# Moving a layer's experts into the block of its attention

**Profile.** The page is one execution under the profiler, slowest core; times in us unless marked ns, Lnnn a source line. Parts: engine busy times, 40 slices in busy tenths (PEclk is TensorE's granted clock), DMA queues, the critical chain, the costliest instruction groups (busy, mean ns, idle before and its releaser), DMA issues. The chain is left out here.

```text
span 938.2 us, 18738 instructions; the slowest of 8 cores (913.8 to 938.2 us)
## 1 busy us (share of the span) xinstructions
PE 825.3 (88%) x7029; PEld 486.3 (52%) x7029; DVE 623.7 (66%) x1085; ACT 584.0 (62%) x1143; POOL 177.8 (19%) x366
## 2 busy tenths in 40 slices
PE   4799999999963788999999999999569947999957
PEld 2453333333341264666666666666437735777745
DVE  3578887888357385677788878883235745888834
ACT  4658777777843545677788888877423533555422
POOL 1540000000000300000011001101001035878500
PEclk9899999999986665788999999999958978999959
DMA  2213344553002557566787788763000022122100
GB/s 69 78 52 96 118 121 123 164 151 93 14 1 104 182 156 203 188 217 221 245 270 232 224 272 271 226 195 88 1 23 9 25 72 62 56 61 61 29 1 6
DMA packets 117105, 112.06 MB, mean 119 GB/s; under 512 B 20617, under 2 KB 104633, under 8 KB 117017
## 3 DMA queue, kind: packets, MB, share of 16 engines
q1 hardware_dynamic: 112873, 109.58, 38.5%
q10 hardware_dynamic: 4144, 1.30, 0.6%
HBM read 64.56 MB, written 45.91 MB: 118 GB/s over the span
## 5 line engine op out<-in xcount | busy, mean ns | idle before, releaser
L1242 DVE TENSOR_REDUCE l_att_negmax<-psum 128x1 f32<-128x1024 f32 x128 | 156.7, 1225 | 46.3 <-PE psum L1150 46.1
L1298 ACT ACTIVATE l_att_probsT<-psum 128x512 f32<-128x512 f32 x256 | 148.8, 597 | 39.7 <-PE psum L1172 38.0
L690 DVE TENSOR_REDUCE l_att_negmax<-psum 128x1 f32<-128x1024 f32 x128 | 156.8, 1225 | 4.4
L688 DVE TENSOR_TENSOR psum<-psum,l_att_bias 128x256 f32<-128x256 f32 (+1 forms) x128 | 52.4, 410 | 84.2 <-PE psum L529 83.5
L762 ACT ACTIVATE l_att_probsT<-psum 128x512 f32<-128x512 f32 x156 | 93.1, 600 | 21.3 <-PE psum L550 17.9
L1172 PE MATMUL psum<-l_att_qb,l_att_kb 75*128 75x512 bf16 x256 | 97.5, 384 | 0.5 <-ACT l_att_probsT L1298 0.3
L1188 PE MATMUL psum<-l_att_probsT,l_att_v 128*32 128x256 f32 x1024 | 81.6, 391 | 0.3 <-issue 0.2
L1150 PE MATMUL psum<-l_att_ka,l_att_qa 72*128 72x512 bf16 x256 | 76.5, 380 | 0.6 <-ACT l_h L975 0.6
L545 PE MATMUL psum<-ident,l_att_windows 128*128 128x128 f32 x352 | 70.8, 292 | 1.6 <-ACT l_att_probsT L762 0.5
L2483 ACT ACTIVATE l_probs<-psum,l_negmax 128x1024 f32<-128x1024 f32 x32 | 35.6, 1114 | 58.0 <-DVE l_negmax L2366 58.0
L774 ACT ACTIVATE l_att_windows<-psum,l_att_negmax 128x256 f32<-128x256 f32 (+1 forms) x128 | 58.8, 460 | 11.5 <-DVE l_att_negmax L690 11.5
(11 more groups left out here) (404 smaller groups left out, 1581.4 us busy)
## 6 DMA issues: line engine op xcount, KB each, us to landing
l_bias_scratch<-l_att_bias_rows SPq DMA_DIRECT2D x16, 1024.0 KB, 9.1
l_att_bias<-l_bias_scratch SPq DMA_DIRECT2D x16, 1024.0 KB, 10.0
l_band_scratch<-l_att_windows SPq DMA_DIRECT2D x32, 512.0 KB, 5.1
l_att_band<-l_band_scratch SPq DMA_DIRECT2D x16, 1024.0 KB, 7.4
l_bias_scratch<-l_fill SPq DMA_DIRECT2D x8, 384.0 KB
l_band_scratch<-l_fill SPq DMA_DIRECT2D x8, 384.0 KB
l_att_qa<-l_q_dram SPq DMA_DIRECT2D x16, 144.0 KB
l_att_ka<-l_k_dram SPq DMA_DIRECT2D x16, 144.0 KB
```

What stands on the lines that cost most here:

```text
L690: nc.vector.tensor_reduce(negmax[head % 2][:, u:u + 1], flat, AX.X, ALU.max, negate=True).then_inc(maxed, 1)
L1242: nc.vector.tensor_reduce(negmax[j][:, u:u + 1], score_bank[s % 2].rearrange("p a n -> p (a n)"), AX.X, ALU.max, negate=True).then_inc(max ...
L1298: nc.scalar.activation(probsT[s % NP][:, h * CH:(h + 1) * CH], turned_bank[h], ACT.Exp).then_inc(probs_ready[h], 1)
```

**Timings so far.**

| | us |
|---|---|
| median of 3 runs | 939.24 (938.11 to 942.31) |
| the profiled execution's own time | 940.04 |
| its span on the slowest core (core 4) | 938.2 |
| spans of the other cores | 913.8 to 934.8 |
| third layer's attention and gate in the trace, from | 690 |
| handoff to the last attention | 751 to 781 |
| loop of 32 score tiles, steady part | 781 to 891 |
| projection and router | 898 to 909 |
| experts' chunks | 909 to 927 |
| contraction and end | 927 to 938.2 |

**Computes.**

```python
# third layer's net: weights are signs
w = (weights >= 0.0) * 2.0 - 1.0
y = clip(x @ w.T * scale + bias, -100, 100)

# last layer: attention with relative positions, 16 heads
attn = softmax((content + relative_shift(pos)) * scale)
s = (attn @ v) @ Wo + bo

# last layer: 8 experts, the best 2 of each token, and a shared net
scores = softmax(xn @ gate_w.T)
topk_w, topk_i = top_k(scores, 2)
combine = scatter(topk_w / (sum(topk_w) + 1e-20) * 2.5)
h = silu(xn @ w_gate[e]) * (xn @ w_up[e])
g = sum_e combine[:, e] * (h @ w_down[e]) + (silu(xn @ sw_gate) * (xn @ sw_up)) @ sw_down
out = x + s * silu(g)
```

**Modification.** The block of the last attention takes in what were the blocks behind it.

- The 14 chunks' up and gate matmuls, Silu and product, without mixing, are issued in the handoff, ahead of the first score tile. Their results stay in buffers that are free by then.
- The router's logits are made there too; its VectorE steps are spread over score tiles 4 to 16, and its exponential stands in ScalarE's stream at tile 2.
- From tile 26 on TensorE turns the mixing weights and spreads them, two chunks at a time; ScalarE copies them out of the accumulator, and GpSimd multiplies the hidden chunks with them.
- The contraction's matmuls are issued among the last heads' products and sums; the transposes, the projection and the end follow in the same block, and the output bias is folded into a part that is made before the projection ends. The store is issued in the block too.
- In the third layer VectorE adds the gate's bias, the eight matmuls of one row are gone, and the first score tile is issued ahead of the values.
- The lower two parts of the queries are made by GpSimd instead of VectorE, and the loads of the fourth head's position stacks are queued earlier.

The core of the diff (the router's steps are the former ones, cut into functions, and are left out):

```diff
-            for part, made in enumerate((q_high, q_middle, q_low)):
-                for x, dram in ((1, qv_dram), (0, q_dram)):
+            for x, dram in ((1, qv_dram), (0, q_dram)):
+                for part, made in enumerate((q_high, q_middle, q_low)):
...
+            def mix_pair(k):
+                pool.wait_ge(pair_kept, k + 1)
+                part = hidden(2 * k, pair_width(k) // NQ)
+                nc.gpsimd.tensor_tensor(part, part, mix_rows[k % 2][:, 0:pair_width(k)], ALU.mult).then_inc(pair_mixed, 1)
...
+            split_queries()
...
+                if head == HB - 2:
+                    mix_pair(0)
+                if head == HB - 1:
+                    mix_pair(1)
+                    mix_pair(2)
+            mix_pair(3)
             place_sums(HB - 1)
+            mix_pair(4)
+            mix_pair(5)
...
-                pe.wait_ge(ones_made, 1)
                 for g in range(NC):
                     for j in range(4):
                         t = 4 * g + j
-                        out = c.psum[:, 4 + g, j * P:(j + 1) * P]
-                        nc.tensor.matmul(out, c.xnT[:, t * P:(t + 1) * P], sign[:, :], start=True, stop=False)
-                        last = nc.tensor.matmul(out, ones[:, :], w["l2_bias"][0:1, :], start=False, stop=True)
+                        last = nc.tensor.matmul(c.psum[:, 4 + g, j * P:(j + 1) * P], c.xnT[:, t * P:(t + 1) * P], sign[:, :],
+                                                start=True, stop=True)
                     last.then_inc(logit_made, 1)
+                scores2(0)
                 for g in range(NC):
                     for j in range(4):
                         t = 4 * g + j
-                        last = nc.tensor.matmul(c.psum[:, 2 + g, j * P:(j + 1) * P], c.xnT[:, t * P:(t + 1) * P], w["l2_values"][:, :],
+                        last = nc.tensor.matmul(c.psum[:, 6 + g, j * P:(j + 1) * P], c.xnT[:, t * P:(t + 1) * P], w["l2_values"][:, :],
...
+            def expert(m):
+                n, wg, wu, _ = chunk(m)
+                after(pe, hidden_made, m - 1)
+                nc.tensor.matmul(expert_bank[m % 2][0:n, 0:NQ], wg, own_xnT[:, :], start=True, stop=True)
+                nc.tensor.matmul(expert_bank[m % 2][0:n, NQ:2 * NQ], wu, own_xnT[:, :], start=True, stop=True).then_inc(expert_made, 1)
...
+            def mix_pair(k):
+                if k == 0:
+                    pe.wait_ge(mix_kept, 1)
+                after(pe, pair_kept, k)
+                for m in range(2 * k, min(2 * k + 2, EK)):
+                    last = nc.tensor.matmul(mix_bank[:, m % 2 * NQ:(m % 2 + 1) * NQ], w["owner"][:, m * P:(m + 1) * P].bitcast(BF16),
+                                            mixT[:, :], start=True, stop=True)
+                last.then_inc(pair_made, 1)
+
+            def contract(chunks):
+                for m in chunks:
+                    if m < EK:
+                        pe.wait_ge(pair_mixed, m // 2 + 1)
+                    n, _, _, wd = chunk(m)
+                    for t in range(QT):
+                        last = nc.tensor.matmul(down_bank[t], hidden(m)[0:n, t * P:(t + 1) * P], wd, start=(m == EK), stop=(m == EK - 1))
+                return last
...
             pe.wait_ge(h_kept, 2)
             keys(0)
             project_values(0)
-            pe.wait_ge(turn_kept[0], NT)
-            unit(0, 0)
-            unit(0, 1)
+            pe.wait_ge(mixed2, NT)
+            expert(0)
             turn_normed(2)
-            unit(1, 0)
-            unit(1, 1)
+            expert(1)
             pe.wait_ge(h_kept, 3)
             keys(1)
+            expert(2)
             project_values(1)
-            unit(2, 0)
-            unit(2, 1)
+            route_logits()
+            expert(3)
+            for r in range(2):
+                unit(0, r)
+            expert(4)
+            expert(5)
+            for r in range(2):
+                unit(1, r)
+            for m in range(6, 9):
+                expert(m)
+            for r in range(2):
+                unit(2, r)
+            for m in range(9, FK):
+                expert(m)
             for n in range(TILES):
                 head, u = divmod(n, QT)
+                if n == 0:
+                    pe.wait_ge(hidden_made, FK - 1)
+                if n == 1:
+                    pe.wait_ge(route, 2)
+                if n == WEIGH:
+                    pe.wait_ge(hidden_made, FK)
                 scores(n, head, u)
                 if head + AHEAD < HB:
                     unit(head + AHEAD, u)
                 weighted(n)
+                if n == TURN_MIX:
+                    turn_mix()
+                if n >= FIRST_PAIR:
+                    mix_pair(n - FIRST_PAIR)
+            mix_pair(PAIRS - 1)
+            pe.wait_ge(fixed, TILES - 1)
+            head_sums(TILES)
+            weighted(TILES)
+            pe.wait_ge(probs_ready, TILES - 1)
+            contract([*range(EK, FK), *range(6)])
+            weighted(TILES + 1)
+            pe.wait_ge(head_done, HB - 2)
+            head_sums(TILES + 2)
+            weighted(TILES + 2)
+            contract(range(6, 8))
+            pe.wait_ge(head_done, HB - 1)
+            head_sums(TILES + 4)
+            contract(range(8, EK)).then_inc(down, 1)
+            pe.wait_ge(head_done, HB)
             pe.wait_ge(fixed, TILES)
-            for n in range(TILES, TILES + SUM - FOLD + 1):
-                if n > TILES and n % QT == 0:
-                    pe.wait_ge(head_done, (n - SUM) // QT)
-                head_sums(n)
-                weighted(n)
+            for x in range(QS):
+                last = nc.tensor.transpose(heads_bank[:, x * ROWS:(x + 1) * ROWS], heads_out[:, x, :], c.ident[0:ROWS, 0:ROWS])
+            last.then_inc(heads_turned, 1)
+            pe.wait_ge(heads_kept, 1)
+            for t in range(QT):
+                last = nc.tensor.matmul(final_bank[:, t * P:(t + 1) * P], headsT[:, t * P:(t + 1) * P], w["l3_o"][:, :], start=True, stop=True)
+            last.then_inc(projected, 1)
...
+            def keep_hidden(m):
+                n = chunk(m)[0]
+                dve.wait_ge(lit_made, m + 1)
+                nc.vector.tensor_tensor(hidden(m)[0:n, :], expert_bank[m % 2][0:n, NQ:2 * NQ], lit[m % 2][0:n, :], ALU.mult)\
+                    .then_inc(hidden_made, 1)
...
-                nc.vector.tensor_scalar(gate[:, 4 * g:4 * g + 4, :], c.psum[:, 4 + g, :].rearrange("p (t d) -> p t d", t=4),
-                                        MAX_VAL, -MAX_VAL, ALU.min, ALU.max).then_inc(clamped, 1)
+                part = gate[:, 4 * g:4 * g + 4, :]
+                nc.vector.tensor_tensor(part, c.psum[:, 4 + g, :].rearrange("p (t d) -> p t d", t=4), rows_bias(w["l2_bias"], 4), ALU.add)\
+                    .then_inc(logit_kept, 1)
+                dve.wait_ge(logit_kept, g + 1)
+                nc.vector.tensor_scalar(part, part, MAX_VAL, -MAX_VAL, ALU.min, ALU.max).then_inc(clamped, 1)
+            max2(0)
...
-            split_keys(0)
+            key_rest(0)
+            keep_hidden(0)
+            key_parts(0)
+            keep_hidden(1)
+            key_rest(1)
+            key_parts(1)
+            keep_hidden(2)
             add_values(0)
-            split_keys(1)
+            keep_hidden(3)
             add_values(1)
+            keep_hidden(4)
+            route_start()
+            for m in range(5, FK):
+                keep_hidden(m)
             side(0, 0)
             for n in range(TILES):
                 top(n, n % QT)
...
                     side(n + 1, (n + 1) % QT)
                 if n > 0:
                     turn(n - 1)
+                if n == 4:
+                    route_softmax()
+                if n == 6:
+                    route_compare()
+                if n == 8:
+                    route_ties()
+                if n == 10:
+                    route_rank()
+                if n == 12:
+                    route_total()
+                if n == 14:
+                    route_weights()
+                if n == 16:
+                    route_parts()
             turn(TILES - 1)
-            for n in range(TILES, TILES + SUM - FOLD + 1):
-                finish(n)
-            dve.wait_ge(head_done, HB)
+            finish(TILES)
+            finish(TILES + 2)
+            finish(TILES + 4)
+            dve.wait_ge(gated3, 1)
+            nc.vector.tensor_tensor(base3, gate3, rows_bias(w["l3_bo"], QT), ALU.mult).then_inc(base_made, 1)
+            dve.wait_ge(base_made, 1)
+            nc.vector.tensor_tensor(base3, base3, c.x[:, 0:QT, :], ALU.add).then_inc(base_made, 1)
+            dve.wait_ge(projected, 1)
+            dve.wait_ge(base_made, 2)
+            nc.vector.tensor_tensor(gate3, final_bank.rearrange("p (t d) -> p t d", t=QT), gate3, ALU.mult).then_inc(scaled3, 1)
+            dve.wait_ge(scaled3, 1)
+            nc.vector.tensor_tensor(c.x[:, 0:QT, :], gate3, base3, ALU.add).then_inc(finished, 1)
...
+            def light(m):
+                n = chunk(m)[0]
```

(125 more changed lines are left out.)

286 lines of the change are left out of this document (99 added, 187 removed).

**Predicted.** The prediction took the kernel, where changed, as bound by order, not TensorE's work: tail -32, handoff 0, loop +4, gate's bias -6, sum -34, so 905 us, between 896 and 914.

**After the run.** Run time went down by 3.9%.

The changed kernel took 901.42 us (median of 4 runs, 894.70 to 907.78), the kernel before 938.67 in the same rounds: a ratio of 0.9606, with a 95% interval of 0.950 to 0.971. Faster.

A forecast was written before the change was run, and what follows sets the result against it.

The forecast's parts named there:

- The tail: Behind the loop: of 40.2 us on the path, 6 to 7 stay, the contraction adds about 1; -32 us.
- The chunks in the handoff: Ahead of the last attention: 14 chunks, estimated at 15 to 17 us, vanish in idle TensorE time; 0, give or take 4.
- The wait at the second score tile: Wait for the fourth head's position stacks: 10 of about 18 us of idle TensorE, loads now earlier; no own term.
- The loop: Last attention's score tiles, TensorE-bound: about 3 us of mixing matmuls and 1 us of router's small VectorE steps; +4.
- The gate's bias: Third layer's front: eight pairs of one-row matmuls at half clock, 0.72 us of each pair's step, are gone; -6.
- The prediction's strongest way to slower: Router steps and ScalarE copies delay each of 32 score tiles by 1.2 us, chunks at half clock; 950 us, slower 0.01.

**Why the prediction was right, and which of its steps were not.**

The prediction forecast 905 us from a sum of -34, and the kernel took 901.4; the block that was changed became 34.0 us shorter, and the launch 37.3, in the median of other executions, where the times at which the cores enter the block vary by more than the 3.3 between. The sum came out so closely by luck, because misjudged terms cancelled: the loop cost 7.8 us more than its term, and the handoff with the second tile's wait gave 7.5 where its term was 0; the gate gave 3.1 more than its term, and the tail 2.1 less. The stages below are cut by VectorE's row maxima, one for each score tile (eight in the third layer, 32 in the last attention, numbered 0 to 31); their times are medians of the 8 cores.

**The tail, forecast -32, measured -29.9.** This is the main cause of the outcome: behind the last score tile the last heads, projection, router, chunks, contraction and end stood in a row for 45.2 us, each waiting for the one before, and 15.4 us are left. With chunks, mixing and contraction alone put back behind the loop the tail took 33.8 us. So 18.4 us are theirs, and 11.5 are left for the router, the merged blocks and the end's early part, which were not taken apart. The mechanism was right; what stays behind the loop was estimated about 2 us short.

**The chunks in the handoff (queries, keys and values made, stored and loaded again), forecast 0 give or take 4, held as far as the chunks go.** Left out, they shorten the handoff by 3.1 us, and put behind the loop they filled, with their mixing, a window of 18. Without them TensorE was busy 20.40 of 31.6 us of the handoff, so most of their work fits into its idle time.

**The wait at the second score tile, forecast as room for the chunks, measured as -6.8 us over tiles 0 to 4.** The prediction named the late position stacks of the fourth head, and their new place in the queue as what brings them earlier. The wait was right: in the kernel before TensorE stood idle for these stacks, 4.79 us on the slowest core, and the step between the first two maxima took 10.0 us, where it now takes 2.7. The prediction put 10 us of idle TensorE around this wait, about twice what stands at it in the trace, counted them as room for the chunks, and gave the end of the wait no term of its own. The new place was not needed: in the changed kernel with the stacks queued as late as before, tiles 0 to 4 took 12.9 us, exactly as with them queued early, and with the store of the values late too 14.3, where the kernel before took 19.6. What the traces show in its place is a chain that is shorter from its beginning: the keys' loads are issued 16.5 us behind the third layer's last maximum instead of 21.9, since ScalarE takes the square roots ahead of its unit copies and VectorE's norm no longer meets a GpSimd product (0.60 us instead of 2.21). That the shorter chain makes the other 5.3 us was read from the traces and not isolated, and no run moved the stacks alone in the kernel before.

**The loop, forecast +4, measured +11.8.** It is the term of the sum that was mis-sized most, in two parts.

First, tiles 25 to 31 became 7.4 us longer, of which the added work (spreading the mixing weights) is 1.6. The rest was a ring of waits: GpSimd's first mixing product was issued behind the last head's values, which waited for TensorE; ScalarE's third copy waited for that product and stood ahead of the next exponential; TensorE waited for ScalarE, 4.03 us, and came back at half clock. With two GpSimd products issued ahead of the values the stretch took 21.9 us instead of 27.7, and the block 203.5 instead of 209.0.

Second, tiles 4 to 25 became 4.4 us longer, as read from the tiles by the router's small VectorE steps, which the prediction priced at 1 us. The costliest of them in the changed kernel (groups by line: busy us, mean ns, idle before), and then the same operations in the kernel before, where they ran alone:

```profile
L2518 DVE TENSOR_SCALAR l_best<-l_best 128x2 f32<-128x2 f32 x1 | 1.9, 1873 | 0.0
L2505 DVE TENSOR_TENSOR l_above<-l_above,l_ties 128x128 f32<-128x128 f32 x1 | 1.9, 1865 | 0.0
L2534 DVE CAST l_mix_parts<-l_route_to 128x16 bf16<-128x16 f32 x1 | 1.8, 1815 | 0.0
...
L2491 DVE TENSOR_TENSOR l_route_to<-l_route_to,l_best 128x16 f32<-128x16 f32 x1 | 1.4, 1384 | 0.0
```

```profile
L2634 DVE TENSOR_TENSOR l_above<-l_above,l_ties 128x128 f32<-128x128 f32 x1 | 0.3, 291 | 0.0
...
L2625 DVE TENSOR_TENSOR l_scores<-l_scores,l_stat 128x16 f32<-128x16 f32 x1 | 0.2, 176 | 0.0
...
L2656 DVE CAST l_mix_parts<-l_scores 128x16 bf16<-128x16 f32 x1 | 0.2, 175 | 0.0
...
L2643 DVE TENSOR_SCALAR l_stat<-l_stat 128x2 f32<-128x2 f32 x1 | 0.2, 169 | 0.0
```

Steps of 0.17 to 0.29 us took 1.38 to 1.87. In the changed kernel's timeline a reciprocal runs at its usual length while GpSimd multiplies, and the product behind it ends 0.04 us after GpSimd's has:

```profile
770.67 1.89 POOL L2056 TENSOR_TENSOR l_v<-l_v_rows,w_fold 128x1024 f32<-128x1024 f32 x1
...
771.01 0.17 DVE L2489 RECIPROCAL l_best<-l_best 128x2 f32<-128x2 f32 x1
...
771.22 1.38 DVE L2491 TENSOR_TENSOR l_route_to<-l_route_to,l_best 128x16 f32<-128x16 f32 x1
```

All four steps began within such a GpSimd product of 1.89 to 1.94 us and ended within 0.14 us of its end. The Trainium skill, page SBUF — State Buffer, section Who interferes with whom, says that a VectorE instruction with two inputs in SBUF contends with a GpSimd instruction that reads SBUF, that `cast` and `tensor_scalar` can contend with GpSimd in their two-port modes, and that in those modes the instruction issued later "fully blocks". The trace agrees for these four, and for the norm above (2.21 us instead of 0.60). Not every overlap shows it: an operation with two SBUF inputs took 0.19 us (at 816.87) and another 0.30 (at 785.88) while a GpSimd addition was under way, in a profile whose GpSimd spans are rough. No run moved the router's steps alone; that they make the 4.4 us rests on the tiles: the four steps from one maximum to the next that hold a blocked operation (from tiles 4, 8, 12 and 16) are 1.1 to 1.7 us longer than before, and the others up to tile 25 differ by less than 0.7.

**The gate's bias, forecast -6, measured -11.1 to the first maximum, of which 2.1 came back within the third layer's eight tiles.** The prediction counted the eight removed matmuls at 0.72 us each and left the other eight, and the clock, where they were. That was the failed step. With the same instructions reading 128 rows instead of one, in the kernel before, the first maximum came at 10.9 us instead of 18.5: the clock, which had stayed at 0.50 or fallen back to it amid the one-row matmuls, stayed at 1.00, and a step of these matmuls took 0.22 us, where beside one-row matmuls it took 0.42 at the same clock. By an estimate from the steps some 4.5 of the 7.6 us are the clock and 3 the longer steps. The other 3.6 us, down to the change's 7.3, are the removed steps (1.8) and the values' matmuls (1.8), which now run behind the first score tile. That is also why the eight tiles take longer: 1.8 us more on cores 0 to 3 (30.8 instead of 29.0), and 0.5 beyond that on cores 4 to 7, beside a granted clock of 0.81 for some 6 us.

**The prediction's strongest way to slower**, 1.2 us more on each of the 32 tiles, happened on four of them (1.1 to 1.7 us), and the chunks at half clock did not come: the handoff ran at 1.00.

**What to carry to other kernels.**

Work that waits in a row behind a loop is worth moving into waits ahead of it, even at its full cost: chunks and mixing filled 18 us behind the loop, while the chunks cost 3.1 in the handoff and the mixing 1.6 in the loop's last tiles, once its order was right. But each engine's order must be walked through with the new work in it, above all where a buffer is freed by an engine that has a wait of its own ahead of that: two products in the wrong place took back 5.8 us. And a small step on VectorE is priced by what GpSimd does at that moment, not by its length alone.

**What the runs showed of the hardware.**

- With every second matmul of one row, TensorE's clock stayed at its low level (0.50) through 11.20 us without a gap on core 4, and likewise on core 3; on the other six it rose to 1.00 and fell back amid the same matmuls (core 0: 0.52 over the 10 us behind, busy all of the time). When all had 128 rows it stayed at 1.00 on all eight cores.
- At a clock of 1.00 a step of these matmuls took 0.42 us beside matmuls of one row and 0.22 with 128 rows throughout.
- Four of VectorE's operations on 128x2 to 128x128 elements took 1.38 to 1.87 us beside a GpSimd product, against 0.17 to 0.29 alone.
- In one execution of the changed kernel the same instructions behind the last maximum took 15.3 to 15.4 us on cores whose clock was 1.00 in the first ten of them, 16.9 where it was 0.81, and 18.1 to 18.2 where it was 0.66.
- Cores that run the same code arrive far apart. In the run with GpSimd's order changed core 4 entered the block 37.5 us behind core 6. The windows of 300 to 420 us, core 4 first, then core 6, show the granted clock at 0.67 and 0.87, and a gain of 5.5 us in the block did not show in the launch's time (915.85 us against 901.42):

```profile
300.00:420.00 120.00, 103.92 (x641) 60.52 (x642) 74.64 (x117) 68.69 (x133) 16.16 (x44) 0.67 0.68 182
```

```profile
300.00:420.00 120.00, 103.92 (x812) 62.42 (x812) 86.61 (x140) 82.66 (x165) 18.12 (x52) 0.87 0.73 219
```
